# Expert tiles ordered by where their tokens begin, with the results added part by part under the experts' products

## The chip, the cores and the metric

The kernel runs on one core of a Trainium2 chip. The metric is the device time of one execution in microseconds (us). Five engines work side by side, each through its own list of instructions: TensorE (PE), VectorE (DVE), ScalarE (ACT), GpSimd (POOL) and SyncE (SP); they wait for each other by semaphores. Transfers are issued by SP, ACT and POOL and are carried out by 16 DMA engines.

## The reference

There are 2048 tokens of width 256. A first block adds gated linear attention over a context of the same length. A second block normalises the tokens again and adds a mixture of experts: a shared expert, and for each token the two best of 16 experts, weighted. Cut to what matters here:

```python
x = x + tanh(g_xattn[0]) * xattn(layernorm(x), ctx, Wq, Wg, bg, Wkv, Wo)
xf = layernorm(x)                                   # (2048, 256)
scores = sigmoid(xf @ gate_w.T)                     # 16 experts in 4 groups
# the two best groups, then the two best experts in them
tw, ti = top_k(masked, 2)
combine = zeros(N, 16).at[arange(N)[:, None], ti].add(tw / tw.sum(-1))
out = silu(xf @ sw1) @ sw2                          # shared expert
for e in range(16):
    out = out + combine[:, e:e+1] * (silu(xf @ w1[e]) @ w2[e])
x = x + tanh(g_ffn[0]) * out
```

## The kernel before

**Tokens.** They stand in B = 16 blocks of P = 128. The attention runs over eight pairs of blocks; the router works on four chunks of four blocks.

**Sending rows.** For each token and each of its two experts, POOL sends the normalised row by an indirect transfer (line 557) into the DRAM tensor sent_rows, where every expert has its own region of 17 blocks of 128 rows. A row carries its destination and its weight. Within an expert the rows stand in the order of the tokens. PE counts who goes where with matmuls of ones and of a triangle (count_slots, lines 1288 and 1291, and count_all, line 1298); DVE turns counts into places. SP and ACT fill up each expert's last block with padding rows (lines 421 and 737).

**Tiles.** A tile is one block of 128 rows of one expert. There are TILES = 47 of them at most, and 47 are always worked through. Tiles 0 to 15 are the first blocks of the E = 16 experts. The others, LATER = 31, go expert by expert: lines 1089 to 1109 count on DVE how many blocks each expert fills (ntiles), sum them up (tile_end), and compare with the tile's number to find its expert (tile_expert) and block (tile_block). Tiles past the last used one work on a block of padding, whose results are dropped.

**One tile.** SP loads the rows (load_first, line 438, for tiles 0 to 14; load_rows, line 446, for the rest, each after the results of the tile 16 before it are stored). PE transposes them (line 1400), ACT copies, PE makes the hidden rows (1410), ACT applies silu (777), PE transposes (1419), DVE copies (hidden, 1120), PE makes the result (1428), DVE weights it (weighted, 1128), POOL scatters it (587) into the DRAM tensor expert_out, which has two rows for each token, one for its lower and one for its higher expert (k = 0 and 1). The stages of four tiles overlap. PE, ACT, DVE and SP run loops of U = 16 tiles; xg has RING = 16 buffers, y_sb YRING = 8.

**The end.** SP waits until the tiles that can hold k = 0 are stored (used_tiles, s_yst; line 469), loads these results in eight transfers of OUTT = 2 blocks (line 472), then does the same for k = 1. DVE adds them to x2_all after its last tile, first all of k = 0, then all of k = 1 (line 1151: 16 adds of 128x512). SP stores each eighth after its second add (line 476), in OUTS = 8 transfers. The results lie in the space "early", where x_all and xn2T_all were.

What sets the order of the work is the text of each engine's program: an engine's instructions run in this order, and a wait holds up all that stands behind it on the same engine.

Of the kernel before, what the change touches and what calls it, by code (L numbers as in the profile page):

```python
# [30 lines left out]
GROUPS, TOP_GROUPS, TOPK = 4, 2, 2  # L31
# [27 lines left out]
def moe_block_kernel(nc, x, ctxT, g_xattn, g_ffn, wqT, wgT, bg, wkvT, woT, gate_wT, w1, w2, sw1, sw2,  # L59
                     consts, out):  # L60
    N, D = x.shape
    B = N // P
# [4 lines left out]
    E = gate_wT.shape[1]  # L67
# [26 lines left out]
    with ExitStack() as ctx:  # L94
        def sb(name, shape, dt=F32):
            return ctx.enter_context(nc.sbuf_tensor(name, shape, dt))

        def sem(name):
            return ctx.enter_context(nc.semaphore(name))
# [7 lines left out]
        sent_rows = nc.dram_tensor("sent_rows", ((E * BLOCKS + 1) * P, ROW), F32, kind="Internal").ap()  # L107
        expert_out = nc.dram_tensor("expert_out", (TOPK * N, D), F32, kind="Internal").ap()
# [4 lines left out]
        def const(name):  # L113
            a, n = CL[name]
            return cst[:, a:a + n]
# [80 lines left out]
        CE = SEND * E  # L196
# [20 lines left out]
        counts = sb("counts", [P, E])  # L217
        more = sk_space[:, 0:(B - 1) * E].rearrange("p (e b) -> p e b", e=E)
        ntiles = sb("ntiles", [P, E])
        ones_e = sb("ones_e", [P, E])  # L220
        tile_end = sb("tile_end", [P, E])
# [3 lines left out]
        blocks_left = sb("blocks_left", [1, E])  # L225
        LATER = TILES - E
        jump = gate_space[0:1, TOPK * B * E:TOPK * B * E + LATER * E].rearrange("p (t e) -> p t e", e=E)
        jumped = sb("jumped", [1, LATER])
        tile_at = sb("tile_at", [1, LATER])
        tile_block = sb("tile_block", [1, TILES], I32)  # L230
        at = (TOPK * B + LATER) * E
        ended = gate_space[0:1, at:at + LATER * E].rearrange("p (t e) -> p t e", e=E)
        tile_expert_f = sb("tile_expert_f", [1, LATER])
# [3 lines left out]
        used_tiles = sb("used_tiles", [1, TOPK], I32)  # L237
# [30 lines left out]
        ps_total = ps_t[:, CE:CE + E]  # L268
# [80 lines left out]
        s_table = sem("tile_table_ready")  # L349
        s_places = sem("places_read")  # L350
# [28 lines left out]
        def spot(it, u):  # L379

            return U * it + u - SKIP, (u - SKIP) % RING, it + (u - SKIP) // RING

        def result_spot(it, u):
            return (u - SKIP) % YRING, (U // YRING) * it + (u - SKIP) // YRING

        @block.sync
        def _(sp):
# [52 lines left out]
            def load_rows(it, u):  # L440
                t, slot, turn = spot(it, u)

                y_slot, y_turn = result_spot(it, u)
# [18 lines left out]
            sp.wait_ge(s_used, 1)  # L462
            used = [sp.value_load(used_tiles[0:1, k:k + 1], min_val=E, max_val=TILES) for k in range(TOPK)]
            sp.wait_ge(s_shared, N // SG)
            results_v = expert_out.rearrange("(k b p) d -> k p b d", p=P, k=TOPK)

            for k in range(TOPK):
                for slot in range(YRING):
                    sp.wait_ge(s_yst[slot], ((used[k] + (YRING - 1 - slot)) >> 3) * 16)
                for g in range(OUTS):  # L470
                    tiles = slice(g * OUTT, (g + 1) * OUTT)
                    sp.dma_start(results[:, k, tiles, :], results_v[k, :, tiles, :]).then_inc(s_res[g * TOPK + k], 16)
            for g in range(OUTS):
                tiles = slice(g * OUTT, (g + 1) * OUTT)
                sp.wait_ge(s_out, (TOPK - 1) * OUTS + g + 1)
                sp.dma_start(out_v[:, tiles, :], x2_all[:, tiles, :]).then_inc(s_done, 16)
# [314 lines left out]
        def _(dve):  # L791
# [205 lines left out]
            nc.vector.memset(ones_e[:, :], 1.0)  # L997
# [3 lines left out]
            for n, name in enumerate(("group_lt", "group_gt")):  # L1001
# [4 lines left out]
                                  ).then_inc(s_setup, 1)  # L1006
            nc.vector.tensor_scalar(region[:, :], const("expert_m64"), 64.0, float(REGION), ALU.add, ALU.mult)
# [33 lines left out]
            def place(c):  # L1041
# [33 lines left out]
            step(V.tensor_copy(counts[:, :], ps_total))  # L1075
            step(V.tensor_tensor(pad_at_f[:, :], counts[0:1, :], region[0:1, :], ALU.add))
# [11 lines left out]
            tl = [P, E, B - 1]  # L1088
            step(V.tensor_tensor(more[:, :, :], counts[:, :].unsqueeze(2).to_broadcast(tl),
                                 const("rows_before")[:, 1:B].unsqueeze(1).to_broadcast(tl), ALU.is_gt))  # L1090
            step(V.tensor_reduce(ntiles[:, :], more[:, :, :], AX.X, ALU.add))
            step(V.tensor_tensor_scan(tile_end[:, :], ones_e[:, :], ntiles[:, :], float(E), ALU.mult, ALU.add))

            tt = [1, LATER, E]
            later = slice(E, TILES)
            V.tensor_scalar(blocks_left[:, :], ntiles[0:1, :], -1.0, float(BLOCKS), ALU.mult, ALU.add)
            step(V.tensor_tensor(ended[:, :, :], tile_end[0:1, :].unsqueeze(1).to_broadcast(tt),
                                 const("tile_no")[0:1, later].unsqueeze(2).to_broadcast(tt), ALU.is_le))  # L1100
            V.tensor_reduce(tile_expert_f[:, :], ended[:, :, :], AX.X, ALU.add)
            step(V.tensor_tensor(jump[:, :, :], ended[:, :, :], blocks_left[:, :].unsqueeze(1).to_broadcast(tt), ALU.mult))
            step(V.tensor_reduce(jumped[:, :], jump[:, :, :], AX.X, ALU.add))
            V.tensor_scalar(tile_expert[:, later], tile_expert_f[:, :], float(E - 1), None, ALU.min)
            V.memset(tile_expert[:, E - 1:E], E - 1)
            V.memset(tile_block[:, E - 1:E], (E - 1) * BLOCKS)
            step(V.scalar_tensor_tensor(tile_at[:, :], jumped[:, :], 1.0 - E, const("tile_no")[0:1, later], ALU.add, ALU.add))
            V.tensor_scalar(tile_block[:, later], tile_at[:, :], float(E * BLOCKS), None, ALU.min).then_inc(s_table, 1)
            V.tensor_copy(used_tiles[:, :], tile_end[0:1, E - TOPK:E]).then_inc(s_used, 1)
# [6 lines left out]
            def hidden(it, u):  # L1116
                t, _, _ = spot(it, u)

                dve.wait_ge(s_hT_ps, t + 1)
                V.tensor_copy(hT[:, u % 2, :], ps_hT[u % 2]).then_inc(s_hT, 1)  # L1120

            def weighted(it, u):
                t, slot, _ = spot(it, u)
                y_slot, y_turn = result_spot(it, u)
                if not isinstance(y_turn, int) or y_turn >= 1:
                    dve.wait_ge(s_yst[y_slot], 16 * y_turn)
                dve.wait_ge(s_y_ps, t + 1)
                V.tensor_scalar(y_sb[:, y_slot, :], ps_y[u % 2], xg[:, slot, D + 1:D + 2], None, ALU.mult).then_inc(s_y, 1)  # L1128

            for u in range(SKIP + 2, U):  # L1130
                hidden(0, u - 2)
                if u >= SKIP + 3:
                    weighted(0, u - 3)
            with dve.Fori(1, NB) as it:
                for u in range(U):
                    hidden(it, u - 2)
                    weighted(it, u - 3)
            for u in range(-2, 0):
                hidden(NB, u)
                weighted(NB, u - 1)  # L1140
            weighted(NB, -1)


            dve.wait_ge(s_shared, N // SG)
            for k in range(TOPK):
                for g in range(OUTS):
                    tiles = slice(g * OUTT, (g + 1) * OUTT)
                    dve.wait_ge(s_res[g * TOPK + k], 16)
                    if k:
                        dve.wait_ge(s_out, (k - 1) * OUTS + g + 1)  # L1150
                    V.tensor_tensor(x2_all[:, tiles, :], results[:, k, tiles, :], x2_all[:, tiles, :], ALU.add).then_inc(s_out, 1)  # L1151
# [3 lines left out]
        def _(pe):  # L1155
# [310 lines left out]
            pe.wait_ge(s_table, 1)  # L1466
# [69 lines left out]
```

## Time and profile before

| | |
|---|---|
| device time, median of 3 runs | 254.42 us (254.41 to 256.55) |
| the profiled execution's own time | 255.82 us |
| its span, first to last instruction | 253.9 us |
| busy: PE, DVE, ACT, POOL | 220.4, 146.1, 108.4, 126.7 us |
| granted TensorE clock, mean | 0.966 of 2.4 GHz |
| DMA | 35.44 MB, mean 140 GB/s |

The profile lists instructions with their start and duration, the line of the kernel and the tiles that they write and read (out<-in). In brackets stands how long the engine was idle before and what released it. Tiles that share space have one name: x_all and early stand for x2_all and results in the rows of the adds. SPq is the issuing of a transfer on SP; its landing is measured from the issue. PEld is the loading of weights into PE.

### The profile page before, as it was taken

The numbers are of one execution on the slowest core, as the hardware profiler recorded it, in microseconds if no ns is written. First come the engines' busy times: TensorE is split into PE (matmuls) and PEld (weight loads), VectorE is DVE, ScalarE is ACT, GpSimd is POOL, SyncE is SP. The second block draws the span as 40 slices with busy tenths as digits, with TensorE's granted clock in tenths as the row PEclk, the third lists the DMA queues.
The fourth block names the chain that finished last, engine by engine and source line by source line (L and its number), as shares of the span: only waits on it lengthen the run. The fifth ranks groups of instructions, "written<-read, shape, count | busy, mean of one in ns | idle before, by whom it ended". The sixth has DMA issues, their size and how long they took to land.

```text
span 253.9 us, 4937 instructions
## 1 busy us (share of the span) xinstructions
PE 220.4 (87%) x1332; PEld 186.0 (73%) x1333; DVE 146.1 (58%) x429; ACT 108.4 (43%) x241; POOL 126.7 (50%) x169
## 2 busy tenths in 40 slices
PE   0787999999979996999999579999999999999700
PEld 0374889898968895947676469899899899899500
DVE  1444545565959595786879704444444444444693
ACT  0362757567646564527662333333333333333000
POOL 1755072433434664547657963545545545545610
PEclk9999999999999999999999859999999999999965
DMA  6792504133140280202226888555443433114998
GB/s 206 245 316 83 158 17 141 56 101 101 57 134 21 76 275 26 83 12 74 85 86 215 201 259 216 174 151 162 129 134 111 131 110 100 55 48 132 323 300 279
DMA packets 33567, 35.44 MB, mean 140 GB/s; under 512 B 4567, under 2 KB 31113, under 8 KB 33548
## 3 DMA queue, kind: packets, MB, share of 16 engines
q1 hardware_dynamic: 26912, 24.58, 33.3%
q0 software_dynamic: 3792, 8.43, 9.6%
q10 hardware_dynamic: 2843, 2.19, 3.0%
q8 instruction: 10, 0.16, 0.2%
q14 instruction: 10, 0.07, 0.1%
HBM read 22.41 MB, written 14.73 MB: 146 GB/s over the span
## 4 chain that ended last, share of the span: by engine, by line
PE 56%; DVE 17%; DMA 7%; issue 6%; POOL 5%; SPq 4%; ACT 3%; ACTq 1%; DVEq 0%; POOLq 0%
PE ps_nd L1410 11%; PE ps_o L1428 8%; PE ps_g L1428 8%; PE ps_kv L1419 4%; DMA gates<-in_g_ffn 4%; PE ps_o L1237 3%; DVE x_all L1151 3%; PE ps_kv L1185 2%; PE ps_q L1400 2%; PE ps_t L1400 2%; DVE stats L797 2%; SPq L420 2%; PE ps_g L1197 2%; PE ps_q L1197 2%; DMA xg<-sent_rows 2%
## 5 line engine op out<-in xcount | busy, mean ns | idle before, releaser
L587 POOL DMA_INDIRECT expert_out<-y_sb,xg x47 | 46.6, 992 | 41.7 <-DVE y_sb L1128 41.1
L557 POOL DMA_INDIRECT sent_rows<-pay,slot_u x32 | 35.1, 1098 | 11.9 <-issue 8.6
L1410 PE MATMUL ps_nd<-w_sb,xnT 128*128 (+1 forms) x188 | 37.0, 321 | 0.0
L1120 DVE COPY xn<-ps_kv 88x256 f32<-88x256 f32 x47 | 19.8, 421 | 29.1 <-PE ps_kv L1419 29.1
L1410 PEld LDWEIGHTS ps_nd<-w_sb,xnT 128*128 128x128 f32 x188 | 29.3, 196 | 0.1
L1428 PE MATMUL ps_o<-w_sb,xn 88*128 (+1 forms) x96 | 24.8, 381 | 0.0
L1428 PE MATMUL ps_g<-w_sb,xn 88*128 (+1 forms) x92 | 23.7, 380 | 0.0
L515 POOL TENSOR_TENSOR ctx_lo<-ctx_sb,ctx_hi 128x512 fp32r<-128x512 f32 x6 | 8.3, 1386 | 25.9 <-ACT ctx_hi L619 25.9
L777 ACT ACTIVATE h_sb<-ps_nd 128x176 f32<-128x176 f32 x47 | 14.9, 317 | 13.2 <-PE ps_nd L1410 13.2
L770 ACT COPY xnT<-ps_q 128x256 f32<-128x256 f32 x24 | 8.9, 372 | 25.5 <-PE ps_q L1400 25.5
L1128 DVE TENSOR_SCALAR y_sb<-ps_o,xg 128x256 f32<-128x256 f32 x24 | 11.6, 483 | 12.1 <-PE ps_o L1428 12.1
L1419 PE MATMUL ps_kv<-cst,h_sb 128*88 128x128 f32 x94 | 18.0, 273 | 0.0
L770 ACT COPY xnT<-ps_t 128x256 f32<-128x256 f32 x23 | 8.6, 372 | 21.5 <-PE ps_t L1400 21.4
L494 POOL TENSOR_TENSOR less_mean<-mv,minus_one 128x2 f32<-128x2 f32 x16 | 3.1, 194 | 29.2 <-DVE mv L802 28.2
L1128 DVE TENSOR_SCALAR y_sb<-ps_g,xg 128x256 f32<-128x256 f32 x23 | 11.1, 484 | 11.4 <-PE ps_g L1428 11.4
L1428 PEld LDWEIGHTS ps_o<-w_sb,xn 88*128 88x128 f32 x96 | 16.3, 190 | 1.6 <-issue 0.4
L612 ACT ACTIVATE pay<-x_all,shift,rstd (+1 forms) x16 | 8.8, 594 | 20.1 <-POOL shift L499 20.1
L813 DVE SCALAR_TENSOR_TENSOR kv_space<-kv_space 128x512 f32<-128x512 f32 x8 | 5.5, 693 | 20.4 <-ACT kv_space L652 20.4
L1428 PEld LDWEIGHTS ps_g<-w_sb,xn 88*128 88x128 f32 x92 | 15.7, 190 | 1.2
L1174 PE MATMUL ps_kv<-wkv_sb,ctx_sb 128*128 128x512 f32 x16 | 9.2, 725 | 7.8 <-DMA wkv_sb<-in_wkvT 7.8
L1237 PE MATMUL ps_o<-wo_sb,q_space 128*128 128x256 f32 x64 | 15.6, 387 | 0.0
L1358 PE MATMUL ps_nd<-w_sb,kv_space 88*128 88x256 f32 x64 | 14.6, 381 | 0.0
(177 smaller groups left out, 506.0 us busy)
## 6 DMA issues: line engine op xcount, KB each, us to landing
xg<-sent_rows SPq DMA_DIRECT2D x47, 129.0 KB, 2.3
w_sb<-in_w SPq DMA_DIRECT2D x32, 176.0 KB
early<-expert_out SPq DMA_DIRECT2D x16, 256.0 KB, 6.8
ctx_sb<-in_ctxT SPq DMA_DIRECT2D x8, 256.0 KB, 2.5
out_x<-x_all SPq DMA_DIRECT2D x8, 256.0 KB, 3.3
sent_rows<-pad_row SPq DMA_DIRECT2D x12, 129.0 KB, 3.6
early<-in_x SPq DMA_DIRECT2D x1, 1280.0 KB, 16.0
expert_out<-y_sb,xg POOLq DMA_INDIRECT x47, 2.5
```

The source lines that it names most:

```text
L557: pool.indirect_dma_start(sent_rows, bass.IndirectOffsetOnAxis(ap=slot_u[:, k, b:b + 1], axis=0), row, None).then_inc(s_sent[k][chunk], 16)
L587: pool.indirect_dma_start(expert_out, bass.IndirectOffsetOnAxis(ap=xg[:, t % RING, D:D + 1].bitcast(U32), axis=0), y_sb[:, t % YRING, :], ...
L770: nc.scalar.copy(xgT[:, u % 2, :], ps_xT[u % 2]).then_inc(s_xT, 1)
L777: nc.scalar.activation(h_sb[:, u % 2, :], ps_h[u % 2], ACT.Silu).then_inc(s_h, 1)
L1120: V.tensor_copy(hT[:, u % 2, :], ps_hT[u % 2]).then_inc(s_hT, 1)
L1128: V.tensor_scalar(y_sb[:, y_slot, :], ps_y[u % 2], xg[:, slot, D + 1:D + 2], None, ALU.mult).then_inc(s_y, 1)
L1197: last = mm(bank[:, c * TOK:(c + 1) * TOK], w[:, k, c * P:(c + 1) * P], v[:, k, :], start=(n == 0), stop=(n == len(products) - 1))
L1237: last = mm(ps_o[:, t * D:(t + 1) * D], aT[:, k, t * P:(t + 1) * P], wo_sb[:, k, :], start=(k == 0), stop=(k == KC - 1))
L1358: last = mm(ps_down[h][:, t * D:(t + 1) * D], hsT[:, g % 2, n, rows], w2_sb[:, at:at + D], start=(n == 0), stop=(n == 1))
L1410: last = mm(ps_h[u % 2], xgT[:, u % 2, k * P:(k + 1) * P], w1_sb[:, bass.ds(e * (KC * HID) + k * HID, HID)], start=(k == 0), stop=(k == KC ...
L1419: last = nc.tensor.transpose(ps_hT[u % 2][:, h * P:(h + 1) * P], h_sb[:, u % 2, h * HH:(h + 1) * HH], ident)
L1428: last = mm(ps_y[u % 2], hT[:, u % 2, h * P:(h + 1) * P], w2_sb[:, bass.ds(e * (2 * D) + h * D, D)], start=(h == 0), stop=(h == 1))
```

## The change

Part g (0 to 7) is the g-th eighth of the tokens, two blocks. Later tiles are now ordered by the part of the tokens in which the tile's first row lies, and within a part by expert. Count_all counts, for each part, each expert's tokens up to and with that part (ps_upto, 8 x 16 columns in place of 16); DVE makes the table from it with one tile to a partition, and since later code wants it in one row, SP stores it to DRAM (table) and loads it back, and PE waits for that (s_turned). used_tiles now has, for each part, the number of tiles after which the part is complete.

SP's loop over load_rows is written out. Behind the row loads of tiles 34, 38, 42 and 46 it loads the results of parts 0 to 3, both k, relying on load_rows' own wait for the tile 16 before; parts 4 to 7 follow with waits on used_tiles. Part g's store follows the loads of part g + 2. DVE's loop is written out too: behind the weighting of tile ADD_AFTER[g] it adds k = 0 of part g, behind the next tile k = 1; for part 7 both stand behind tile 46. The diff, cut:

```diff
+        table = nc.dram_tensor("table", (2, TILES - E), I32, kind="Internal").ap()
+        PART_DONE = E + 2
+        ADD_AFTER = (24, 28, 32, 36, 38, 40, 42, 46)
-        ps_total = ps_t[:, CE:CE + E]
+        ps_upto = ps_t[:, CE:CE + OUTS * E]
@@ sync
             def load_rows(it, u):
-                sp.wait_ge(s_yst[y_slot], 16 * (y_turn + 1 - RING // YRING))
+                if t >= RING:
+                    sp.wait_ge(s_yst[y_slot], 16 * (y_turn + 1 - RING // YRING))
             sp.wait_ge(s_table, 1)
-            with sp.Fori(1, NB) as it:
-                for u in range(U):
-                    load_rows(it, u)
-            used = [sp.value_load(used_tiles[0:1, k:k + 1], ...) for k in range(TOPK)]
+            for n, col in enumerate((block_col, expert_col)):
+                sp.dma_start(table[n:n + 1, :].rearrange("o t -> t o"), col[:, :]).then_inc(s_table_out, 16)
+            sp.wait_ge(s_table_out, 32)
+            for n, row in enumerate((tile_block, tile_expert)):
+                sp.dma_start(row[0:1, E:], table[n:n + 1, :]).then_inc(s_turned, 16)
+            sp.wait_ge(s_turned, 32)
+            LOADED = (TILES - RING - PART_DONE) // 4 + 1
+            used = {g: sp.value_load(used_tiles[0:1, g:g + 1], ...) for g in range(LOADED, OUTS)}
             sp.wait_ge(s_shared, N // SG)
-            (all loads of k = 0, all of k = 1, then the eight stores)
+            for t in range(E - 1, TILES):
+                load_rows((t + SKIP) // U, (t + SKIP) % U)
+                part, rest = divmod(t - RING - PART_DONE, 4)
+                if part >= 0 and rest == 0:
+                    load_results(part)
+                    if part >= 2:
+                        store(part - 2)
+            for g in range(LOADED, OUTS):
+                for slot in range(YRING):
+                    sp.wait_ge(s_yst[slot], ((used[g] + (YRING - 1 - slot)) >> 3) * 16)
+                load_results(g)
+                store(g - 2)
+            store(OUTS - 2)
+            store(OUTS - 1)
@@ vector
-            step(V.tensor_copy(counts[:, :], ps_total))
-            step(V.tensor_tensor(pad_at_f[:, :], counts[0:1, :], region[0:1, :], ALU.add))
+            step(V.tensor_tensor(pad_at_f[:, :], ps_upto[0:1, (OUTS - 1) * E:], region[0:1, :], ALU.add))
+            V.tensor_scalar(further, ps_upto[0:LATER, :], 63.75, 1.0 / P, ALU.add, ALU.mult)
-            (the table: 14 steps, four of them on 1x496)
+            (the table: 21 steps, most of them on 31x128)
+            def add_results(g, k):
+                tiles = slice(g * OUTT, (g + 1) * OUTT)
+                dve.wait_ge(s_res[g * TOPK + k], 16)
+                if k:
+                    dve.wait_ge(s_out, TOPK * g + k)
+                V.tensor_tensor(x2_all[:, tiles, :], results[:, k, tiles, :], x2_all[:, tiles, :], ALU.add).then_inc(s_out, 1)
+            adds = {}
+            for g, t in enumerate(ADD_AFTER):
+                for k in range(TOPK):
+                    adds.setdefault(min(t + k, TILES - 1), []).append((g, k))
+            for t in range(2, TILES + 3):
+                if t - 2 < TILES:
+                    hidden((t - 2 + SKIP) // U, (t - 2 + SKIP) % U)
+                if t >= 3:
+                    weighted((t - 3 + SKIP) // U, (t - 3 + SKIP) % U)
+                    for g, k in adds.get(t - 3, []):
+                        add_results(g, k)
-            (the loops of hidden and weighted, and behind them the 16 adds)
@@ tensor, count_all
-                    mm(ps_total, ones_b[:, :], chosen[:, b, :], start=(b == 0), stop=(b == B - 1))
+                    part = b // OUTT
+                    mm(ps_upto[:, part * E:].rearrange("p (g e) -> p g e", e=E), ones_b[:, :],
+                       chosen[:, b:b + 1, :].to_broadcast([P, OUTS - part, E]), start=(b == 0), stop=(b == B - 1))
-            pe.wait_ge(s_table, 1)
+            pe.wait_ge(s_turned, 32)
```

## Rows read from the trace of the kernel before

**Rows 1.** Windows: stretch, its us, busy per engine, clock, DMA share, GB/s.
```profile
146.00:152.00 6.00, 4.71 (x19) 3.80 (x20) 0.09 (x1) 1.75 (x5) 3.83 (x4) 0.54 0.86 256
...
174.00:224.00 50.00, 50.00 (x316) 45.25 (x315) 23.81 (x53) 17.92 (x52) 26.06 (x27) 1.00 0.38 110
...
240.00:254.00 14.00, 0.00 (x0) 0.00 (x0) 9.72 (x17) 0.00 (x0) 1.84 (x2) 0.63 0.91 293
```

**Rows 2.** Chain of waits, one tile's period: start us, us, what.
```profile
226.11 0.22 PE ps_q L1400 x2
226.33 0.60 PE ps_nd L1410 x4
227.15 0.86 PE ps_g L1428 x4
228.01 0.22 PE ps_t L1400 x2
```

**Rows 3.** Timeline 225 to 242 us: start us, us, engine, line, operation.
```profile
225.28 0.42 DVE L1120 COPY xn<-ps_kv 88x256 f32<-88x256 f32 x1 [0.48 <-PE ps_kv L1419]
...
226.88 0.73 PEld L1428 LDWEIGHTS ps_g<-w_sb,xn 88*128 88x128 f32 x4
...
230.79 0.98 POOL L587 DMA_INDIRECT expert_out<-y_sb,xg  x1 [0.92 <-DVE y_sb L1128]
...
239.47 0.98 POOL L587 DMA_INDIRECT expert_out<-y_sb,xg  x1 [0.31 <-issue]
239.61 0.48 DVE L1128 TENSOR_SCALAR y_sb<-ps_o,xg 128x256 f32<-128x256 f32 x1 [0.62 <-PE ps_o L1428]
240.01 9.71 DVE L1151 TENSOR_TENSOR x_all<-early,x_all 128x512 f32<-128x512 f32 x16
240.76 1.39 POOL L587 DMA_INDIRECT expert_out<-y_sb,xg  x1 [0.30 <-issue]
```

**Rows 4.** Line 1151, the adds: ns min/median/max, first and last start us.
```profile
L1151 DVE TENSOR_TENSOR x_all<-early,x_all x16: 680/683/684, 240.0 to 249.0; 128x512 f32<-128x512 f32 x16
```

**Rows 5.** Timeline of SP: the ninth load of results, the last store.
```profile
236.06 0.36 SPq L472 DMA_DIRECT2D early<-expert_out  x1
...
249.85 0.72 SPq L476 DMA_DIRECT2D out_x<-x_all  x1
```

**Rows 6.** Landings: all of line 472, 476, 587; tile 40's scatter alone.
```profile
DMA to landing us min/median/max: 3.0/6.8/7.6
...
DMA to landing us min/median/max: 2.8/3.3/3.6
...
DMA to landing us min/median/max: 2.1/2.5/7.3
...
DMA to landing us min/median/max: 3.7/3.7/3.7
```

**Rows 7.** Timeline 131 to 152 us: counting on PE, a send, DVE.
```profile
131.75 0.55 PE L1298 MATMUL ps_t<-chosen,ones_b 128*128 128x16 bf16 x16
132.18 0.57 PE L1291 MATMUL ps_t<-chosen,ones_b 128*128 128x64 bf16 x15
132.79 0.17 DVE L1075 COPY counts<-ps_t 128x16 f32<-128x16 f32 x1 [0.41 <-PE ps_t L1291]
...
140.24 4.00 POOL L557 DMA_INDIRECT sent_rows<-pay,slot_u  x1 [0.30 <-issue]
...
151.91 0.42 DVE L1120 COPY xn<-ps_kv 88x256 f32<-88x256 f32 x1 [6.76 <-PE ps_kv L1419]
```

**Rows 8.** First row loads and their landing, a gate load, tile 15's transposes.
```profile
L438 SPq DMA_DIRECT2D xg<-sent_rows x15: 328/432/509, 142.5 to 156.5; - x15
...
DMA to landing us min/median/max: 2.4/3.4/5.5
...
gates<-in_g_ffn ACTq DMA_DIRECT2D x1, 0.5 KB, 10.0
...
174.54 0.38 PE L1400 MATMUL ps_t<-cst,xg 128*128 128x128 f32 x2
```

More of the change, by code:

```diff
@@ L216, in moe_block_kernel @@
         tw = sb("tw", [P, B])
[L217 to L221, printed above, removed]
         slot_u = sb("slot_u", [P, TOPK, B], U32)
@@ new lines, in _, with load_results @@
+            sp.wait_ge(s_turned, 32)
+            LOADED = (TILES - RING - PART_DONE) // 4 + 1
+            used = {g: sp.value_load(used_tiles[0:1, g:g + 1], min_val=E, max_val=TILES) for g in range(LOADED, OUTS)}
+            results_v = expert_out.rearrange("(k b p) d -> k p b d", p=P, k=TOPK)
+            def load_results(g):
+                tiles = slice(g * OUTT, (g + 1) * OUTT)
+                for k in range(TOPK):
+                    sp.dma_start(results[:, k, tiles, :], results_v[k, :, tiles, :]).then_inc(s_res[g * TOPK + k], 16)
@@ new lines, in store @@
+            def store(g):
+                tiles = slice(g * OUTT, (g + 1) * OUTT)
+                sp.wait_ge(s_out, TOPK * (g + 1))
+                sp.dma_start(out_v[:, tiles, :], x2_all[:, tiles, :]).then_inc(s_done, 16)
+            sp.wait_ge(s_shared, N // SG)
+            for t in range(E - 1, TILES):
[5 more added lines that the diff above has]
+                        store(part - 2)
@@ L1084, in _ @@
             V.tensor_scalar(rows_late[:, :], fewest[:, :], P - 0.5, None, ALU.is_lt).then_inc(s_late, 1)
[L1088 to L1092, printed above, removed]
@@ L1096, in _ @@
[L1096 to L1102, printed above, removed]
@@ L1103, in _ @@
-            step(V.tensor_reduce(jumped[:, :], jump[:, :, :], AX.X, ALU.add))
-            V.tensor_scalar(tile_expert[:, later], tile_expert_f[:, :], float(E - 1), None, ALU.min)
+            step(V.tensor_scalar(further, further, ROUND, None, ALU.add))
+            step(V.tensor_scalar(further, further, -ROUND - 1.0, 0.0, ALU.add, ALU.max))
+            V.tensor_copy(new[:, 0:E], further[:, 0:E])
+            step(V.tensor_tensor(new[:, E:], further[:, E:], further[:, :-E], ALU.subtract))
+            V.scalar_tensor_tensor(beyond.rearrange("p (g e) -> p g e", e=E),
+                                   region[0:LATER, :].unsqueeze(1).to_broadcast([LATER, OUTS, E]), 1.0 / P,
+                                   further.rearrange("p (g e) -> p g e", e=E), ALU.mult, ALU.add)
@@ new lines, in _ @@
+            step(V.tensor_tensor_scan(upto, const("ones")[0:LATER, :], new, float(E), ALU.mult, ALU.add))
+            V.tensor_copy(used_tiles[:, :], upto[0:1, :].rearrange("p (g e) -> p g e", e=E)[:, :, E - 1]).then_inc(s_used, 1)
+            V.tensor_scalar(behind_all[:, :], upto[:, GE - 1:GE], tile_no[0:LATER, :], float(E * BLOCKS), ALU.is_le, ALU.mult)
+            V.tensor_tensor(beyond, beyond, upto, ALU.subtract)
+            step(V.tensor_tensor(begun, upto, new, ALU.subtract))
+            step(V.tensor_scalar(begun, begun, tile_no[0:LATER, :], None, ALU.is_le))
@@ new lines, in _ @@
+            step(V.scalar_tensor_tensor(held, upto, tile_no[0:LATER, :], begun, ALU.is_gt, ALU.mult))
+            V.tensor_tensor(worth.rearrange("p (g e) -> p g e", e=E), held.rearrange("p (g e) -> p g e", e=E),
+                            const("expert_m64")[0:LATER, :].unsqueeze(1).to_broadcast([LATER, OUTS, E]), ALU.mult)
+            step(V.tensor_tensor(held, held, beyond, ALU.mult))
+            V.tensor_reduce(expert_sum[:, :], worth, AX.X, ALU.add)
+            step(V.tensor_reduce(block_sum[:, :], held, AX.X, ALU.add))
@@ L1105, in _ @@
+            V.tensor_scalar(expert_col[:, :], expert_sum[:, :], 64.0, float(E - 1), ALU.add, ALU.min)
+            step(V.scalar_tensor_tensor(block_sum[:, :], block_sum[:, :], tile_no[0:LATER, :], behind_all[:, :], ALU.add, ALU.add))
             V.memset(tile_expert[:, E - 1:E], E - 1)
             V.memset(tile_block[:, E - 1:E], (E - 1) * BLOCKS)
-            step(V.scalar_tensor_tensor(tile_at[:, :], jumped[:, :], 1.0 - E, const("tile_no")[0:1, later], ALU.add, ALU.add))
-            V.tensor_scalar(tile_block[:, later], tile_at[:, :], float(E * BLOCKS), None, ALU.min).then_inc(s_table, 1)
@@ L1109, in _ @@
-            V.tensor_copy(used_tiles[:, :], tile_end[0:1, E - TOPK:E]).then_inc(s_used, 1)
+            V.tensor_scalar(block_col[:, :], block_sum[:, :], 1.0, float(E * BLOCKS), ALU.add, ALU.min).then_inc(s_table, 1)
             for g in range(N // SG):
@@ L1128, in weighted @@
                 V.tensor_scalar(y_sb[:, y_slot, :], ps_y[u % 2], xg[:, slot, D + 1:D + 2], None, ALU.mult).then_inc(s_y, 1)
[L1130 to L1151, printed above, removed]
+            def add_results(g, k):
+                tiles = slice(g * OUTT, (g + 1) * OUTT)
+                dve.wait_ge(s_res[g * TOPK + k], 16)
[4 more added lines that the diff above has]
+            for g, t in enumerate(ADD_AFTER):
+                assert t >= min(PART_DONE + 4 * g, TILES - 1)
+                for k in range(TOPK):
+                    adds.setdefault(min(t + k, TILES - 1), []).append((g, k))
[6 more added lines that the diff above has]
+                        add_results(g, k)
         @block.tensor
```

36 lines of the change are left out of this document (14 added, 22 removed).

## The prediction

> **What bounds the kernel now.** I read the windows by stage first. From 174 to 224 us, in the middle of the experts' tiles, PE is busy in all of the 50 us at granted clock 1.00 (2.4 GHz) while DVE works 23.81 us and POOL 26.06; from 240 to 254 PE does nothing, DVE 9.72 us and the DMA engines 0.91 of the time [rows 1]. So there are two stages with two limits: PE sets the pace of the tiles, and a tail follows in which only adding and storing is left. The chain of waits shows the pace: it stays on PE, and from one tile's transposes at 226.11 to the next at 228.01 are 1.90 us [rows 2]. The timeline shows the other engines inside that period: DVE's copy of the hidden rows (0.42 us, after 0.48 idle) and its weighting (0.48 us), then POOL's scatter (0.98 us) [rows 3]. DVE thus has 1.90 - 0.42 - 0.48 = 1.00 us free in each tile, POOL 0.92. The last weighting runs from 239.61 to 240.09; behind it stand 16 adds, started at 240.01 and over 9.71 us later, at 249.72 [rows 3]. One add of 128x512 takes 0.683 us [rows 4], at a pitch of 9.71/16 = 0.607. The last store is issued at 249.85 [rows 5]; with the longest landing, 3.6 us [rows 6], that is 253.45, and the span ends at 253.9. So the tail from the last weighting is 13.8 us, and PE waits for none of it.
>
> The order of tiles is why the adds stand there. Counting the reference's routing for the given inputs, the experts' rows fill 41 tiles (0 to 40); 41 to 46 are spare. Tiles now go expert by expert, so no token is finished before the last experts are.
>
> **The change, part by part.**
>
> *Order.* The later tiles are sorted by the eighth of the tokens in which they begin. By the same count the parts are complete after 16, 16, 17, 23, 29, 33, 35 and 41 tiles. The number of tiles, their row loads, PE products and scatters stay. PE: 0.
>
> *Adds moved under the tiles.* 14 of 16 adds now follow the weightings of tiles 24 to 43, never more than one behind a tile. A tile with one costs DVE 0.42 + 0.48 + 0.68 = 1.58 us of 1.90 [rows 3, 4]. The add follows the weighting and fills a gap of 0.48, so the next hidden copy comes some 0.2 us late. In the timeline that copy ends at 225.70 and PE loads it as weights at 226.88 [rows 3]: 1.18 us to spare. I cost this at 0; the cover is that slack, and without it 14 x 0.2 = 2.8 us would be lost. A delayed weighting delays its PSUM bank, which PE wants two tiles later: 0.
>
> What stands behind a waiting add is the next hidden copy, and behind that PE, so a load that is late stops everything. SP issues the loads of part g at tile 34 + 4g for g = 0 to 3, when tile 18 + 4g is stored, and the add comes after tile 24 + 4g (36 for g = 3): 6 tiles = 11.4 us. Scatter (3.7 us to landing), two issues (under 1 us) and a lone landing (3.0 to 3.6) take some 8 [rows 6]. Parts 4 to 6 are complete by tiles 28, 32 and 34 and added after 38, 40 and 42; SP reaches them behind the stores of parts 2, 3 and 4, which wait for adds after tiles 33, 37 and 39. The tightest is part 6: about 5 tiles, 9.5 us. Part 7 needs tile 40, scattered at 230.79 [rows 3], 3.7 us to land: 234.5. In the trace the ninth load, which waits for that same tile and eight slot counts, goes out at 236.06 [rows 5]; so both loads are out by 236.6 and, at 3.0 to 3.6 us for a load with little traffic, land by 240.2, against adds at 240.01 and 240.7. Just in time; at the 6.8 us of the present burst of sixteen [rows 6] it would be 243.4 and 2.7 us late. I take 0 (between two loads the queue is nearer to the quiet 3.0) and keep 2.7 for the range.
>
> *Tail that is left.* Two adds, the second waiting for the first: 240.01 + 2 x 0.70 = 241.4. Before, it was 249.7: **-8.3 us**. The last store goes out alone. The eight landings lie between 2.8 and 3.6 [rows 6], the last of eight at 3.6; I take 3.2, **-0.4 us**; both ends give 0 to -0.8. POOL's last scatter started at 240.76 and was stretched to 1.39 beside the adds [rows 3]; from there with 2.5 to 3.7 us to land [rows 6] it is in by 243.3 to 244.5, ahead of the store (241.6 + 3.2 = 244.8), though not by much.
>
> *POOL beside the adds.* The large shared adds show what an add does to a transfer that POOL issues: one indirect send beside them took 4.00 us [rows 7], a scatter takes 0.98. So POOL may stand still for the length of an add: 0.98 + 0.68 + 0.30 between two = 1.96 against 1.90. Over the eight tiles in a row with an add that is half a microsecond of lag; nobody waits for it except part 7.
> The Trainium skill, "SBUF — State Buffer", section "Who interferes with whom", calls that port an exclusive lock: whichever of the two starts first keeps it for its whole instruction. By that rule an add could wait for a scatter too, which speaks against moving adds beside scatters. The trace agrees for POOL's side (4.00 us), but the add at 240.01 starts inside the scatter of 239.47 to 240.45 [rows 3].
>
> *Stores moved.* Seven of eight stores go out under the tiles, and SP's and DVE's loops are written out. PE kept 1.90 us while the present burst of loads ran from 231 on, and a late instruction has DVE's free 1.00 us and SP's lead of 16 tiles as cover, so 0.
>
> *The table.* It comes before the tiles. count_all's 16 products widen from 16 to between 128 and 16 columns. They took 0.55 us; 15 products of 64 columns took 0.57 [rows 7], so 64 columns are nearly free and only six products are wider: +0.1 to +0.3 us, and this is on the path to the paddings and first loads. DVE drops the copy of the counts (0.17 [rows 7]) and puts one 128-wide step in its place; another small step moves in ahead of the first tokens and one leaves: 0. I take **+0.15 us**. The new chain of 21 small steps replaces 14, and no one waits: after the shared adds, which end at 145.15, DVE stands idle 6.76 us before the first hidden copy at 151.91 [rows 7]. If all of that were on the path, it would cost well under 1 us.
>
> *The table's way through memory.* Two transfers out, a wait, two back, a wait, four register reads and the wait for the shared adds (long done at 145.15), on SP's queue ahead of tile 15's rows; PE waits for the table there too. SP issues the last of the first loads at 156.5 [rows 8] and is free at 157.0. The trace has no such transfer; the nearest rows are the same queue's row loads, 2.4 to 5.5 us to land, median 3.4, and far off the gate load of 0.5 KB at the kernel's start, 10.0 [rows 8]. With 3.4 and four issues of 0.43: 157.0 + 1.7 + 6.8 + some 2 for the reads (half a microsecond each, about an issue) = 167.5, and another 3.4 for the rows: 170.9. PE wants tile 15 at 174.54 [rows 8]: 3.6 us to spare. SP then catches up, as one load takes it under 1 us. I take 0; with 5.5 each time it is 177.2, 2.7 us late; with 10.0 twice, below.
>
> **Sum.** -8.3 - 0.4 + 0.15 = -8.55 us; span 253.9 to 245.35. The profiled execution took 255.82 us, 1.4 above the median of 254.42; it would take 247.3, and the median 245.9.
>
> **Rivals.**
> *Part 7 comes late.* Its loads land as in the burst, or tile 40's scatter is held back by the adds: 2.7 us, 248.6. For it: scatters took up to 7.3 us to land [rows 6], and the margin is almost nothing. Against it: little else is in flight then.
> *The table is late; this ends on the other side.* At 10.0 us a trip SP reaches tile 15's rows at 157.0 + 1.7 + 20 + 2 = 180.7 and they land at 184.1: PE stands 9.6 us. After such a stop the first tiles run slower: from 146 to 152 the granted clock was 0.54 [rows 1]; say 2 us. 245.9 + 9.6 + 2 = 257.5. It costs something from trips of about 5 us on, and is slower than before from about 8.5 us each. Against it: the 10.0 belongs to a start with all weights in flight.
> *Adds blocked by scatters.* If each moved add waited for a whole scatter, DVE would need 1.58 + 0.98 = 2.56 us in these tiles, 0.66 over the pace: 14 x 0.66 = 9.2 us, 255.1, no change. Against it: the add at 240.01.
> *It does not do what it says*: were many more tiles used than counted, the last parts would finish with the last tiles and the loads would follow the last scatter: some 4 + 4 us back, 253. Only the routing decides that.
>
> **Numbers.** As forecast, 245 to 247.5: 0.73. Part 7 late, or a table some 3 us late, 247.5 to 250: 0.18. Blocked adds or no effect, 252 to 256: 0.06. Table far too late: 0.03. The range takes the forecast and most of the second case: 244.9 (store landing in 2.8, nothing lost in front) to 249.0. About 1%, 2.5 us, is what a measurement can tell from no change. Faster 0.92, same 0.05, slower 0.03.
>
> **What would show it.** In the changed profile: PE's period still 1.90 us between tiles 24 and 43; single adds of 0.68 us behind weightings and two after the last one; one store after them instead of eight; the last add some 8 us earlier. Wrong would be: PE idle before tile 15 with SP or a DMA as releaser (table), DVE idle before an add with a load as releaser (late part), adds longer than 0.68 or started only at a scatter's end (port), or a last landing that is not the store's.

## The result and the profile after

Beside the kernel before on one chip (255.48 us median), the changed kernel took **253.62 us** (250.54 to 254.05): a ratio of 0.9889, 95% interval 0.984 to 0.9937, faster by 1.1%, some 2.8 us by the ratio (1.9 between the medians). Forecast were 8.55 us. The profiled execution took 253.79 us, its span is 252.0 us. All ratios in this document leave out single slow runs: two of the changed kernel's six in experiment 7 (256.99 and 258.76 us) and one of the kernel before in experiment 6 (816.19 us).

First the windows (stretch, its us, busy per engine, clock, DMA share, GB/s) of the changed kernel, the same stretches as in [rows 1]:

```profile
174.00:224.00 50.00, 49.46 (x309) 44.04 (x308) 26.16 (x58) 17.50 (x51) 26.71 (x26) 1.00 0.69 197
240.00:254.00 14.00, 2.97 (x14) 1.96 (x12) 3.69 (x8) 0.06 (x1) 4.11 (x4) 0.67 0.21 67
```

In the middle DVE has its adds (26.16 us in place of 23.81) and the DMA engines are busier (0.69 against 0.38), while PE still has 49.46 us of 50. In the last stretch DVE works 3.69 us, not 9.72, and the DMA engines 0.21, not 0.91. So the adds and stores did go under the tiles. And yet the span is long: in that last stretch nearly nothing works.

The timeline of the changed kernel, 236 to 254 us (start us, us, engine, line, operation; answers to [rows 3]):

```profile
237.34 0.87 SPq L477 DMA_DIRECT2D early<-expert_out  x2
...
239.61 0.68 DVE L1165 TENSOR_TENSOR x_all<-early,x_all 128x512 f32<-128x512 f32 x1
239.97 1.18 POOL L610 DMA_INDIRECT expert_out<-y_sb,xg  x1 [0.72 <-DVE y_sb L1158]
...
242.94 0.98 POOL L610 DMA_INDIRECT expert_out<-y_sb,xg  x1 [0.31 <-issue]
243.49 1.48 DVE L1165 TENSOR_TENSOR x_all<-early,x_all 128x512 f32<-128x512 f32 x2
244.23 0.98 POOL L610 DMA_INDIRECT expert_out<-y_sb,xg  x1 [0.30 <-issue]
```

The last weighting ends at 243.57, two adds follow until 244.97, and the last scatter begins at 244.23. No arithmetic stands behind these, and the span goes on to 252.0. What ends it stands in the view of line 94, where every engine finishes its program; the long entry there is POOL's DRAIN, in the following its drain. The view's columns are engine, operation, count, the duration in ns (min/median/max), first and last start. In the changed kernel:

```profile
L94 POOLq DRAIN  x1: 8140/8140/8140, 243.6 to 243.6; - x1
...
L94 SPq COMPARE_BRANCH  x1: 42/42/42, 247.1 to 247.1; - x1
L94 SPq DRAIN  x1: 7/7/7, 247.3 to 247.3; - x1
L94 SPq EVENT_SEMAPHORE  x1: 17/17/17, 251.9 to 251.9; - x1
```

SP has seen the last store and every scatter land by 247.1 and is through at 247.3; then it waits 4.6 us for POOL, whose drain runs from 243.6 to 251.7. The same view of the kernel before, a row that the prediction did not use:

```profile
L94 POOLq DRAIN  x1: 10277/10277/10277, 240.1 to 240.1; - x1
...
L94 SPq COMPARE_BRANCH  x1: 38/38/38, 253.5 to 253.5; - x1
```

There the drain ended at 250.4, 3.1 us ahead of SP's last wait: it was hidden below the adds and stores. The change took that cover away.

The second place is the table's way. The chain of waits of the changed kernel (start us, us, what):

```profile
158.82 10.16 DMA table<-expert_col
...
169.25 2.33 DMA tile_expert<-table
...
174.80 2.17 DMA xg<-sent_rows
...
177.01 0.44 PE ps_t L1431 x2
```

From the first store of the table at 158.48 to tile 15's row load at 174.80 SP needs 16.3 us, and tile 15 begins as its rows land. Cut at the choice of the last chunk (the last DVE instruction that writes chosen), the fifth and the eighteenth tile's transposes, the last weighting's end and the span's end, the two profiled executions give:

| us | choice of the last chunk at | to tile 4 | tile 4 to 17 | tile 17 to last weighting | to the end |
|---|---|---|---|---|---|
| before | 131.00 | 22.60 | 24.74 | 61.74 | 13.79 |
| after | 132.60 | 23.20 | 25.79 | 61.98 | 8.41 |
| difference | +1.60 | +0.60 | +1.05 | +0.24 | -5.38 |

The sum is -1.9, the difference of the spans. The first column lies ahead of all changed code but one small step on DVE, which came in place of another at the start: PE's granted clock was 0.69 between 100 and 104 us, and 1.00 before. Another trace of the kernel before has this dip too (0.65, choice at 132.90), so it belongs to single executions of either kernel.

### The profile page after: what moved, and what is told of

The parts are those of the page before. It is cut to its first block, busy times and chain, and to the rows that moved or that the text cites. A ratio compares the mean times of both kernels' runs of the same rounds, so it can differ in the third digit from the quotient of the medians.

```text
span 252.0 us, 4884 instructions
## 1 busy us (share of the span) xinstructions
PE 223.0 (89%) x1332; PEld 187.5 (74%) x1333; DVE 146.7 (58%) x436; ACT 108.5 (43%) x241; POOL 129.3 (51%) x169
## 4 chain that ended last, share of the span: by engine, by line
PE 50%; DVE 14%; DMA 11%; SPq 8%; issue 6%; POOL 5%; ACT 2%; POOLq 1%; DVEq 0%; ACTq 0%
PE ps_nd L1441 8%; PE ps_o L1459 6%; PE ps_g L1459 6%; DMA table<-expert_col 4%; PE ps_kv L1203 4%; PE ps_o L1266 3%; PE ps_kv L1450 3%; SPq L425 3%; DMA wkv_sb<-in_wkvT 3%; PE ps_kv L1214 2%; PE ps_g L1226 2%; PE ps_kv L1277 2%; PE ps_q L1226 2%; SPq L443 2%; DVE stats L820 2%
## 5 line engine op out<-in xcount | busy, mean ns | idle before, releaser
L610 POOL DMA_INDIRECT expert_out<-y_sb,xg x47 | 49.0, 1042 | 40.1 <-DVE y_sb L1158 39.5
L1459 PEld LDWEIGHTS ps_o<-w_sb,xn 88*128 88x128 f32 x96 | 16.3, 190 | 2.3 <-issue 1.0
L1203 PE MATMUL ps_kv<-wkv_sb,ctx_sb 128*128 128x512 f32 x16 | 9.8, 770 | 7.6 <-DMA wkv_sb<-in_wkvT 7.6
```

What stands on the lines that cost most here:

```text
L610: pool.indirect_dma_start(expert_out, bass.IndirectOffsetOnAxis(ap=xg[:, t % RING, D:D + 1].bitcast(U32), axis=0), y_sb[:, t % YRING, :], ...
L1203: last = mm(ps_kv[:, 512 * t:512 * t + 2 * D], ctx_sb[:, k, t * P:(t + 1) * P], wkv_sb[:, k, :], start=(k == 0), stop=(k == KC - 1))
L1459: last = mm(ps_y[u % 2], hT[:, u % 2, h * P:(h + 1) * P], w2_sb[:, bass.ds(e * (2 * D) + h * D, D)], start=(h == 0), stop=(h == 1))
```

## The experiments

The theory: POOL's drain, fixed to its last scatter, sets the end and takes 4.4 us back, and the table's trip costs 1.05 us. The rivals are named with each run. The edits are cut to the lines that matter; what stands in round brackets, or behind a @@, tells in words what the code there does. The times in the expectations are those of the first chip; other chips ran the same kernels some 1 to 3 us slower, so ratios and stretches of the traces are compared.

**1. Without the spare tiles' scatters.** Tiles 41 to 46 hold no tokens here; their scatters write nothing.

```diff
-            for t in range(TILES):
+            for t in range(41):
                 scatter_results(t)
@@ sync: the last wait counts the scatters of 41 tiles
```

> The scatters of tiles 41 to 46 are left out; for these inputs those tiles hold padding only. Theory (POOL's end sets the end): in the changed kernel POOL's drain ends at 251.7 us, 7.5 us after its last scatter began, while SP is through at 247.3. With tile 40's scatter as the last one the drain ends near 240 and the span ends with the last store, 3.9 us after the last weighting: 4.5 us less than in the changed kernel, median about 249. Rival (the drain follows the last adds or stores, whatever POOL did): the drain still ends some 6.8 us after the last add and the time stays at 253 to 254.

Measured: 251.56 us against 258.32 for the kernel before on that chip, ratio 0.9754 (0.9684 to 0.9825); by this ratio it would be 249.2 on the first chip, where about 249 was expected. The view of line 94 of this kernel:

```profile
L94 POOLq DRAIN  x1: 7458/7458/7458, 233.4 to 233.4; - x1
...
L94 SPq COMPARE_BRANCH  x1: 43/43/43, 246.5 to 246.5; - x1
```

The drain is over at 240.9, SP is last at 246.5, and the end comes 3.98 us after the last weighting in place of 8.41. So the drain sets the end in the changed kernel, and it costs 4.43 us; the rival, a drain that follows the last adds or stores, falls.

**2. The same in the kernel before.** If the six scatters cost by themselves, this kernel wins too; if it is the drain, nothing happens.

```diff
-            for t in range(TILES):
+            for t in range(41):
                 scatter_results(t)
@@ sync: the last wait counts the scatters of 41 tiles
```

> The kernel before, without the scatters of its six spare tiles (41 to 46, whose results are dropped). Theory (in the kernel before POOL's drain was hidden below the sixteen adds and the eight stores): POOL's drain ends some 10 us earlier, near 240, and the time does not change: ratio 0.995 to 1.005. Rival (the six scatters cost by themselves, through the port or the DMA engines they share with the adds and the loads): 1 to 4 us faster, as when they were left out of the changed kernel.

Measured: ratio 1.0008 (0.9968 to 1.0047). The line 94 view:

```profile
L94 POOLq DRAIN  x1: 7262/7262/7262, 232.3 to 232.3; - x1
...
L94 SPq COMPARE_BRANCH  x1: 38/38/38, 254.8 to 254.8; - x1
```

The drain ends at 239.5, 11 us earlier than in the kernel before, and the time stays: it was covered there. The rival, scatters that cost by themselves, falls.

**3. The table turned on PE**, without memory: two small products and two DVE copies into the row.

```diff
-            (two transfers out, a wait, two transfers back)
-            sp.wait_ge(s_turned, 32)
+            sp.wait_ge(s_turned, 1)
@@ tensor, behind the counting
+            for n in range(2):
+                last = mm(ps_rows[n], table_cols[:, n:n + 1], ident[0:LATER, 0:LATER], start=True, stop=True)
@@ vector
+            V.tensor_copy(tile_block[:, E:], ps_rows[0])
+            V.tensor_copy(tile_expert[:, E:], ps_rows[1]).then_inc(s_turned, 1)
```

> The table is turned into a row by two small matmuls on PE and two copies on DVE; no transfer goes to DRAM and back. Theory (the trip of 10.2 + 2.3 us holds tile 15 up): PE has no idle time before tile 15's transposes, and from there to the last weighting it takes the 65.5 us of before instead of 66.6; with the 0.3 us before tile 15, 1.3 us in all, the end still POOL's drain some 8.4 us after the last weighting; median near 252.3. Rival (the stumble comes from entering PE's loop with the table's registers): only the 0.3 us are gained.

Measured: 253.0 us, ratio 0.9779 (0.9733 to 0.9826). From tile 4 to 17 it took 24.74 us, as before; the tail stayed at 8.41. So the 1.05 us are the trip through memory, and the rival falls: PE's entry into its loop is the same here. It is the trace that shows this microsecond; the ratios of the changed kernel alone, 0.9889 and 0.9819 (experiment 7), lie almost 2 us apart.

**4. The order alone.** The table and the order stay; loads, adds and stores go back behind the last tile.

```diff
-        ADD_AFTER = (24, 28, 32, 36, 38, 40, 42, 46)
+        ADD_AFTER = (46,) * 8
@@ sync: all load_results(g) behind the last row load, then all store(g)
```

> New order and new table, but all loads, adds and stores of results behind the last tile again. Theory: the moved adds cost the tiles nothing, so the time from tile 15's transposes to the last weighting is that of the changed kernel (66.6 us) or up to 0.3 less; the tail is as long as before (13.8 us) or up to 2 us longer, as each second add now waits for the one ahead of it. Span 256 to 260. Rival (the moved adds are what slowed the tiles): 65.5 us between those two points.

Measured in a single run: 261.51 us against 258.32 (257.18 to 259.75). Tile 4 to 17 took 26.43, so the table is late without any moved add. From tile 17 to the last weighting it took 61.73 us; the kernels with moved adds take 61.78 to 62.37, eight traces, mean 62.04. So the moved loads, adds and stores cost 0.3 us under the tiles on average, 0.6 at most. The tail was 15.88, 2.1 longer than before: in this run the order without the moved work is a loss.

Where the 0.3 us arise can be read too. PE's sequencer, which hands PE its instructions, reads a number of the table out of tile_expert once a tile. The reads in the changed kernel, then in the kernel before (columns as in the views of line 94):

```profile
L1464 PEldq TENSOR_LOAD <-tile_expert x32: 296/303/982, 177.6 to 236.6; - x32
...
L1433 PEldq TENSOR_LOAD <-tile_expert x32: 296/301/491, 174.1 to 233.1; - x32
```

In the changed kernel one read took 0.98 us (from 213.5) and one 0.86 (from 225.1), and behind them tile 35 came 0.18 us late and tile 41 0.07. In seven of the eight traces with moved work tiles 35, 40 or 41 come late behind such a read, by the read's time less 0.7 to 0.8 us; the eighth (experiment 5's first) and the five traces without moved work have neither. Why these reads are slow beside the moved work stays open.

**5. One transfer of pairs.** Block and expert stand side by side, 31 pieces of 8 bytes go out in one transfer and come back in one.

```diff
-            for n, col in enumerate((block_col, expert_col)):
-                sp.dma_start(table[n:n + 1, :].rearrange("o t -> t o"), col[:, :]).then_inc(s_table_out, 16)
+            sp.dma_start(table, table_cols[:, :]).then_inc(s_table_out, 16)
```

> The two columns go out in one transfer of 31 pieces of 8 bytes instead of two transfers of 31 pieces of 4. Theory (the pieces are written one after the other, by one DMA engine): it lands in 4 to 6 us instead of 10.2, the table is there some 5 us earlier and PE has no idle time before tile 15. Rival (the row loads queued ahead of it make it late): about 10 us again.

> The changed kernel with only its table's trip altered: one transfer of 31 pieces of 8 bytes out and one back. Theory: tiles 15 and 16 no longer wait (1.05 us), the tail stays at 8.4 us past the last weighting: 0.8 to 1.3 us below the changed kernel, and 4 to 5 us above the version that also leaves out the spare scatters. Rival (the table's trip is hidden by slack elsewhere): no difference from the changed kernel.

Measured: 252.45 us in a single run, then 252.63 against 257.6 before, ratio 0.9798 (0.976 to 0.9836). From the store's issue to the issue of the load back it took 5.5 and 4.6 us in place of 10.5, and tile 4 to 17 was 24.75 us: in the traces the whole 1.05 us are back. In the ratio it doesn't show by itself: that of the changed kernel on this chip is 0.9819 (0.9764 to 0.9874). The tail stayed at 8.41 and 8.42.

**6. A column of 32.** One row more in each column, to see whether the number 31 is what makes the store slow.

```diff
-        block_col = sb("block_col", [LATER, 1], I32)
+        block_col = sb("block_col", [LATER + 1, 1], I32)
```

> The changed kernel with each of the table's two columns one row longer: 32 pieces of 4 bytes out in place of 31 (the 32nd is not read back). In the changed kernel the 31 pieces of a column all went through one DMA engine and the second column landed 10.2 us after its issue. Theory (one engine worked through the pieces one by one, which the Trainium skill's count of engines by a common divisor would explain): 32 pieces spread over 16 engines, both columns land within 3 to 5 us, tile 15's rows are asked for before 170, tiles 15 and 16 come at 1.90 us and the time falls by about 1 us, to that of the version with pairs. Rival (a store of 4-byte pieces is slow on any engine, or the table waits behind other traffic): the second column still takes 8 us or more and the tiles 15 and 16 are late as before. The tail stays at 8.4 us either way.

Measured: ratio 0.977 (0.971 to 0.9831). The view of the table's store in this kernel:

```profile
L463 SPq DMA_DIRECT2D table<-block_col x1: 339/339/339, 157.2 to 157.2; - x1
L463 SPq DMA_DIRECT2D table<-expert_col x1: 427/427/427, 157.6 to 157.6; - x1
...
DMA to landing us min/median/max: 4.4/6.1/7.7
```

The second column landed in 7.7 us, not 10.2, which was enough: tiles 15 and 16 came at 1.90 us. But 7.7 is not the 3 to 5 that was expected, and tile 15's rows were asked for at 170.75, not before 170. The Trainium skill, "DMA: Bandwidth & Descriptors", section "Why a DMA increments its semaphore by 16 and not by 1", says that a transfer uses the largest number of engines, up to 16, that divides its outer size, so that 127 partitions sit on one. The trace agrees: in the trace files the semaphore of the two stores is raised 32 times in this kernel, 16 for each column, and 4 times in the changed kernel (158.90 and 159.35, 0.4 and 0.5 us behind the issues, where no landing in the trace took under 2.0, then 162.93 and 168.97). So here each column landed in sixteen shares and there in one, though the trace names no engine for a packet. One share is not the whole reason, as the pairs raise theirs twice too and landed in 4.6 to 5.5 us, and the sixteen shares of the second column here still took up to 7.7. One short transfer behind another is slow in both; what the second waits for stays open.

**7. The changed kernel and the kernel before again**, for what varies between executions.

> The changed kernel unaltered, a second trace and more runs beside the others. Theory: span about 8.4 us past the last weighting, ended by POOL's drain; tiles 15 and 16 late by about 1.05 us together; ratio to the kernel before 0.98 to 0.994. The stretch from the last chunk's choice to the fifth tile was 23.2 us in its first trace and 22.6 in the one trace of the kernel before: if that is the change's work, it is 23 or more here and 22.6 or less in the trace of the kernel before without its spare scatters; if it is chance, the two overlap.

> The kernel before, unaltered, another trace. From the choice of the last chunk to the sixth tile's transposes it took 24.5 and 25.6 us in the two traces of kernels with the old order, and 25.1 to 26.8 in eight traces with the new one. If the new order slows the first tiles' start by about one microsecond, this trace shows 25.7 or less; if the difference is chance, it falls anywhere from 24.5 to 26.8. The tail from the last weighting to the end is 13.4 to 13.8 us either way, and POOL's drain ends some 3 us ahead of the end.

> As the run above, a further trace of the kernel before: 25.7 us or less from the last chunk's choice to the sixth tile if the new order slows the start, anywhere from 24.5 to 26.8 if it is chance.

Measured: ratio of the changed kernel 0.9819 (0.9764 to 0.9874) on this chip; tail 8.42, tile 4 to 17 25.96. The tails of the kernel before were 13.82 and 13.41. From the last chunk's choice to tile 4 all four traces with the old order took 22.60 to 23.88 (mean 23.42), nine with the new one (the first, and those of experiments 1 and 3 to 8) 23.20 to 24.91 (mean 24.14). The ranges overlap, and the expectation's own test, 25.7 us at most to the sixth tile in the kernel before, gave 25.35 and 25.79: whether the new order slows the first tiles by some 0.7 us stays open. The first row load goes out 10.9 to 11.5 us after the choice in the old and 11.3 to 11.9 in the new; most of the spread lies behind it, in the landing of the first rows.

**8. Both causes taken away**, for any routing: the pairs, and scatters of the tiles 39 to 46 only where the tile holds tokens.

```diff
-            for t in range(TILES):
+            for t in range(TILES - YRING):
                 scatter_results(t)
+            pool.wait_ge(s_used, 1)
+            used_all = pool.value_load(used_tiles[0:1, OUTS - 1:OUTS], min_val=E, max_val=TILES)
+            for t in range(TILES - YRING, TILES):
+                with pool.If(used_all > t):
+                    scatter_results(t)
@@ sync: the table as in experiment 5; the last wait for scatters is left out
```

> The changed kernel with two edits: the table goes through memory as one transfer of 31 pieces of 8 bytes out and one back, and POOL issues the scatters of the tiles 39 to 46 only if the tile holds tokens (here 39 and 40 do). Theory (POOL's drain behind its last scatter sets the end, and the table's trip costs about one microsecond): POOL's drain ends some 7.5 us after tile 40's scatter begins, near 241, well before SP's last store has landed; the span ends about 4.0 us after the last weighting instead of 8.4, so 4.4 us are won there and some 1.1 us in front of the tiles 15 and 16: about 5.5 us below the changed kernel. Rival (the drain is only a sign, the end is set by the transfers in flight or by the last store): the end stays 8 us behind the last weighting and only the 1.1 us of the table are won. Rival (POOL's branches and register reads cost what the scatters gave): tile 40's scatter is late, part 7's loads and its two adds with it, by up to 2 us.

Measured: **249.15 us** against 257.6, ratio 0.9662 (0.9624 to 0.97), 8.7 us faster than the kernel before. Below the changed kernel on this chip it lies 4.0 us by the ratios, where 5.5 were expected; in the traces the two stretches give 4.4 and 1.0 to 1.2. The view of line 94 of this kernel:

```profile
L94 POOLq DRAIN  x1: 6510/6510/6510, 233.1 to 233.1; - x1
...
L94 SPq COMPARE_BRANCH  x1: 43/43/43, 245.2 to 245.2; - x1
```

SP is last again, 3.98 us after the last weighting, and tile 4 to 17 takes 24.75. POOL's branches delayed nothing that anyone waits for: tile 40's scatter starts 9.31 us ahead of the last weighting's end, as in the changed kernel; part 7's two loads go out at 235.42, its adds run from 241.56.

## Why the prediction was wrong

The range ended at 249.0 and the time was 253.62. None of the four rivals names the larger cause, POOL's drain; the second names the table's trip, with other sizes. By the steps:

- **Tail that is left: failed.** The prediction set POOL's last scatter at "in by 243.3 to 244.5, ahead of the store" and so let the store set the end. It counted the scatter's landing, which did come ahead of the store's, and put at nothing that POOL itself must finish: its drain ends 7.5 us after that scatter begins (244.23 to 251.74). Of the forecast -8.7 us, -5.38 were left. The row was there before the change, 10.28 us from 240.1. Worked out from it: in the kernel before the drain ended 9.6 us after the last scatter's start at 240.76 [rows 3], and a change that leaves the scatters where they are leaves this end too, but for what fewer adds beside it may give: the span could not come down from 253.9 to 245.35 without 5 us of it going away, and 2.1 did (9.6 to 7.5). Without the drain (experiments 1 and 8) the tail is 3.98: the adds and stores gave 9.8 us, more than forecast, as the lone store landed in 2.1 us where 3.2 was taken.
- **The table's way through memory: failed by size.** Forecast: 13.9 us from SP's first store to the landed rows of tile 15, with 3.6 to spare. Measured: 18.5 (158.48 to 176.96), so 4.6 more, 1.0 beyond the slack. SP started 1.5 us later and PE was 2.2 us later than before, so the rows came only 0.27 us late; PE lost these at tile 15 and 0.78 at tile 16, whose rows had landed at 178.12. The 0.78 is a second price of the wait: PE's sequencer stood at it, began its first read of tile_expert only at 177.58 (0.49 us), and the next product, which stands behind that read in PE's program, began at 178.73. In the kernel before the same read began at 174.1, ahead of tile 15's transposes. Out it took 10.5 us with both issues where 4.3 was taken; back 2.6, also for 4.3; the reads 3.2 for 2.0; the rows landed in 2.17 for 3.4. A later load took SP 1.15 us, not under 1, which PE's 1.90 still covers. The bound was there (2.7 late at 5.5 a trip), the value taken was the median of transfers of 129 KB for one of 124 bytes. A scatter issued at 158.67, between the two stores, landed as late as they did: the longest landing of line 610 became 10.5 us, from 7.3 [rows 6]; which of them held up the other isn't shown.
- **Adds under the tiles at 0: nearly right.** Each add stands right behind its weighting and takes 0.68 us; PE's period beside them is 1.90 but for tiles 35 (2.08) and 41 (1.97), which came behind two slow reads of the table (experiment 4). Over the whole stretch 0.24 us here and 0.3 on average.
- **Loads in time: right.** No add waited for one. Part 7's loads, "just in time" by the prediction, went out at 237.34 and were asked for at 243.49, 6.2 us later, where it had 3.9 (236.06 to 240.01). PE's delay moved both ends alike; tile 40's scatter landed in 2.3 us, not 3.7, and SP, with no burst to issue, sent the loads 0.8 us behind that landing, not 1.6.
- **POOL beside the adds: right in what it costs, wrong in size.** A scatter beside an add takes 1.18 us, not 0.98 + 0.68, and no lag builds up. The Trainium skill, "SBUF — State Buffer", section "Who interferes with whom", has one of the two wait for the other's whole instruction, for an add with two inputs in SBUF where POOL's instruction reads SBUF; of the moved adds and the scatters neither does here. The rival of adds blocked by scatters is out: the last adds begin at 243.49 inside a scatter (242.94 to 243.92).
- **count_all +0.15: right in size**, PE's 16 products took 0.72 in place of 0.55 us [rows 7], though eight products are wider than 64 columns and not six. The stores moved: 0, right.
- **The range:** its lower end, 244.9, doesn't come out of its reasons, which give 245.9 - 0.4 - 0.15 = 245.35. Nothing hangs on it.

With the two failed terms put in (+4.4 of drain, +1.05) the sum would have been -8.55 + 5.5 = -3.1; the runs gave -2.8 and, at 0.9819 of 257.6, -4.7. And the version without both causes is 8.7 us faster, close to the forecast sum. That both meet so well is partly luck: the store's 1.1 us more, the slow reads' 0.3 less and what the first tiles may have lost are in neither sum.

## What to carry to other kernels

Before forecasting what a shorter tail gives, list when each engine's program ends, its drain included, and not only when its last transfer lands: the span can't come down below the next of these ends. POOL, which issued indirect transfers up to the last moment, had an end of its own here, 7.0 to 9.6 us behind the start of the last of them, so scatters that wrote nothing were worth leaving out. A wait on the engine that sets the pace can cost more than its length, as here 0.78 us behind 0.27, where its sequencer has reads of its own to make behind it. A transfer of many tiny pieces is to be priced from its own kind, or bounded by the worst in the trace, and never by the median of large ones; here one transfer of pairs beat two of single values (4.6 to 5.5 us for 10.5).

## What was not expected of the hardware

- POOL's drain ends 7.0 to 7.5 us after the start of its last indirect transfer, in nine traces with at most a few adds beside it (the changed kernel: 244.23 to 251.74; experiment 1: 233.63 to 240.9; experiment 2, with none beside: 232.50 to 239.5), and 9.2 to 9.6 us in four where sixteen adds follow (the three of the kernel before, and experiment 4). The last scatter had landed by 247.1 in the changed kernel, 4.6 us before the drain's end, so it isn't the landing that the drain waits for; what it is stays open. The Trainium skill, "VectorE: DVE Perf Modes", section "The DRAIN you can't avoid", gives the drains that belong to every program as about 12 ns on all five engines; SP's 7 ns come near that, ACT's 346, DVE's 705, PE's 1027 and POOL's 8140 in the changed kernel do not, and the measurement decides.
- Two stores of 31 pieces of 4 bytes: by the raises of their semaphore the first landed in 4.4 us, the second in 10.2, and a scatter issued beside them in 10.5. In the three other traces with such stores the first took 4.9 to 9.6 us, the second 9.4 to 11.2.
- A read of one number by PE's sequencer took 0.30 us as a rule, and 0.85 to 1.32 where tile 35, 40 or 41 came late behind it.
